# Expert scores applied to the activations of the second token half, with one PSUM bank for all its down products

**Trace summary.** The page is one execution under the profiler, slowest core; times in us unless marked ns, Lnnn a source line. Parts: engine busy times, 40 slices in busy tenths (PEclk is TensorE's granted clock), DMA queues, the critical chain, the costliest instruction groups (busy, mean ns, idle before and its releaser), DMA issues.

```text
span 236.5 us, 3389 instructions
## 1 busy us (share of the span) xinstructions
PE 202.1 (85%) x889; PEld 140.4 (59%) x889; DVE 197.0 (83%) x876; ACT 125.0 (53%) x221; POOL 35.5 (15%) x28
## 2 busy tenths in 40 slices
PE   7960667937887789989899999997998999999995
PEld 2850454625454558543355668675785688878874
DVE  5855798999999996995797886997699997999983
ACT  2650333687766544799200687874343565556650
POOL 8000000000000000006700100033432220222430
PEclk9997785996899999999999999999999999999999
DMA  6046699411121212000000000014477121311101
GB/s 245 5 139 149 150 404 368 137 48 59 40 68 33 69 35 72 17 3 0 1 0 0 3 0 0 1 55 131 146 207 182 42 91 63 119 44 44 54 37 44
DMA packets 14100, 19.56 MB, mean 83 GB/s; under 512 B 1722, under 2 KB 9466, under 8 KB 13826
## 3 DMA queue, kind: packets, MB, share of 16 engines
q1 hardware_dynamic: 13106, 18.42, 24.8%
q10 hardware_dynamic: 976, 0.93, 1.2%
HBM read 15.45 MB, written 3.87 MB: 82 GB/s over the span
## 4 chain that ended last, share of the span: by engine, by line
DVE 41%; PE 37%; DMA 7%; issue 7%; ACT 6%; DVEq 0%; ACTq 0%
DVE ring L887 10%; DVE mring L882 7%; PE bank L1332 7%; DVE mring L880 7%; PE bank L1334 7%; PE bank L1333 7%; DVE act_lo L1082 4%; DVE act L1067 4%; PE bank L1162 3%; DMA dist_dram<-DT 2%; PE bank L1315 2%; ACT signs L699 2%; DMA Dk<-dist_dram 2%; PE bank L1172 2%; PE bank L1316 2%
## 5 line engine op out<-in xcount | busy, mean ns | idle before, releaser
L1228 PE MATMUL bank<-ring,c 128*128 128x256 f32 (+2 forms) x80 | 27.9, 435 | 21.9 <-DVE ring L887 21.9
L744 ACT ACTIVATE silu<-bank 128x512 f32<-128x512 f32 x42 | 25.0, 598 | 28.7 <-PE bank L1334 28.7
L644 ACT ACTIVATE K<-bank,c 128x256 f16<-128x256 f32 (+2 forms) x40 | 17.6, 509 | 36.8 <-PE bank L1229 36.7
L1067 DVE TENSOR_TENSOR act<-silu,bank 128x512 f32<-128x512 f32 x42 | 28.7, 685 | 9.3 <-ACT silu L744 7.0
L887 DVE TENSOR_TENSOR_SCAN ring<-mring,Dk 128x33 f32<-128x33 f32 x142 | 32.2, 227 | 5.1 <-DMA Dk<-dist_dram 5.0
L1228 PEld LDWEIGHTS bank<-ring,c 128*128 128x128 f32 x80 | 15.1, 214 | 32.4 <-DVE ring L887 30.9
L1332 PE MATMUL bank<-xT_hi,gu_hi 128*128 128x512 f32 x82 | 32.9, 401 | 0.9 <-DVE act L1067 0.9
L1082 DVE TENSOR_TENSOR act_lo<-act,act_hi 128x512 fp32r<-128x512 f32 x42 | 33.1, 791 | 0.2 <-issue 0.2
L1333 PE MATMUL bank<-xT_lo,gu_hi 128*128 128x512 f32 x82 | 32.4, 396 | 0.0
L1334 PE MATMUL bank<-xT_hi,gu_lo 128*128 128x512 f32 x82 | 32.4, 395 | 0.0
L880 DVE TENSOR_TENSOR mring<-ring 128x32 f32<-128x32 f32 x142 | 27.4, 193 | 5.9
(11 more groups left out here) (199 smaller groups left out, 354.7 us busy)
## 6 DMA issues: line engine op xcount, KB each, us to landing
score_wide<-score_dram SPq DMA_DIRECT2D x16, 256.0 KB, 3.3
gu_w<-w_gu SPq DMA_DIRECT2D x1, 2688.0 KB, 11.6
sign_dram<-K SPq DMA_DIRECT2D x16, 128.0 KB, 1.7
dn_w<-w_down SPq DMA_DIRECT2D x1, 1344.0 KB, 14.9
score_mix<-score_dram SPq DMA_DIRECT2D x8, 160.0 KB, 3.3
Dk<-dist_dram SPq DMA_DIRECT2D x4, 260.0 KB, 4.5
masks<-sign_dram SPq DMA_DIRECT2D x15, 64.0 KB
dist_dram<-DT SPq DMA_DIRECT2D x3, 264.0 KB, 2.8
```

The costliest lines, as they stand in the source:

```text
L744: nc.scalar.activation(silu[:, v % 2, :], bank[v % 2][:], ACT.Silu).then_inc(silu_ready, 1)
L1067: product = nc.vector.tensor_tensor(out=act[:, v % 2, :], in0=silu[:, v % 2, :], in1=bank[2 + v % 2][:], op=ALU.mult)
L1228: mm(dst, orderly, left, start=True, stop=False)
```

**Timings so far.**

| what | value |
|---|---|
| time, median of 3 (lowest to highest) | 239.34 us (238.88 to 239.49) |
| the profiled execution: its time | 238.33 us |
| the profiled execution: its span | 236.5 us |
| TensorE matmul busy | 202.1 us (85%) |
| VectorE busy | 197.0 us (83%) |
| ScalarE busy | 125.0 us (53%) |
| GpSimd busy | 35.5 us (15%) |

**Task.**

```python
B, S, H, E, I, MAX_K, A_HID = (2, 256, 128, 8, 336, 6, 50)
...
mask = rank < sampled_k[..., None]
scores = jnp.where(mask, probs, 0.0).astype(hidden_states.dtype)
out = jnp.zeros_like(hidden_states)
for e in range(E):
    g = jnp.einsum('bsh,ih->bsi', hidden_states, gate_w[e])
    u = jnp.einsum('bsh,ih->bsi', hidden_states, up_w[e])
    y = jnp.einsum('bsi,hi->bsh', jax.nn.silu(g) * u, down_w[e])
    out = out + scores[..., e:e + 1] * y
...
x = x + jnp.tanh(g_ffn[0]) * _L0_ffn_ref(_layernorm(x, axis=-1), ...)
```

**Change tried.** In the second half every tile's activation is multiplied by its scores on VectorE, and all 21 down products are summed in PSUM bank 4. The eight scalings, the GpSimd sums and the copy of the mixed bank are left out there. At the end VectorE copies the bank to SBUF in two parts, and TensorE transposes them. For the last tile alone silu is computed once the gate product is there, and it is the silu that is multiplied by the scores, ahead of the product with up. The first half stays as it was.

```diff
-SCALE_FIRST = (0, UNITS - 3, UNITS - 2)
+SCALE_FIRST = (0,)
+WHOLE_BANK = 4
...
+WEIGHED = [v for v in range(V_TOTAL) if v >= V_HALF or v in MIX_TILES]
...
             def wide_load(u):
 
-                if u >= WIDE_RING:
+                if u - WIDE_RING >= EXPERTS:
+                    sp.wait_ge(act_ready, unit_tiles(u - WIDE_RING)[-1] + 1)
+                elif u >= WIDE_RING:
                     sp.wait_ge(scaled_ready, u - WIDE_RING + 1)
...
             def silu_tile(v):
-                sc.wait_ge(gu_psum, v + 1)
+                if v == V_TOTAL - 1:
+                    sc.wait_ge(last_gate_psum, 1)
+                else:
+                    sc.wait_ge(gu_psum, v + 1)
...
+            def weights_of(v):
+                h, e, m, w = tile_of(v)
+                if e == MIX:
+                    dve.wait_ge(mix_score_in[m], 16 * len(mix_pieces(m)) * (h + 1))
+                    return score_mix[:, m]
+                u = h * EXPERTS + e
+                dve.wait_ge(wide_in[u % WIDE_RING], 16 * (u // WIDE_RING + 1))
+                return score_wide[:, u % WIDE_RING, :]
+
             def product(v):
...
+                if v == V_TOTAL - 1:
+                    nc.vector.tensor_tensor(out=silu[:, v % 2, :], in0=silu[:, v % 2, :], in1=weights_of(v), op=ALU.mult).then_inc(last_weighed, 1)
+                    dve.wait_ge(last_weighed, 1)
+                    dve.wait_ge(gu_psum, V_TOTAL)
                 product = nc.vector.tensor_tensor(out=act[:, v % 2, :], in0=silu[:, v % 2, :], in1=bank[2 + v % 2][:], op=ALU.mult)
-                if tile_of(v)[1] == MIX:
+                if v in WEIGHED and v < V_TOTAL - 1:
                     product.then_inc(up_read, 1)
-                    dve.wait_ge(up_read, MIX_TILES.index(v) + 1)
-                    m = tile_of(v)[2]
-                    dve.wait_ge(mix_score_in[m], 16 * len(mix_pieces(m)) * (v // V_HALF + 1))
-                    product = nc.vector.tensor_tensor(out=act[:, v % 2, :], in0=act[:, v % 2, :],
-                                                      in1=score_mix[:, m], op=ALU.mult)
+                    dve.wait_ge(up_read, WEIGHED.index(v) + 1)
+                    product = nc.vector.tensor_tensor(out=act[:, v % 2, :], in0=act[:, v % 2, :], in1=weights_of(v), op=ALU.mult)
                 product.then_inc(act_ready, 1)
...
-            def scale_last(side):
...
+            def keep_whole(side):
+
+                own = slice(side * P * 2, (side + 1) * P * 2)
+                dve.wait_ge(down_psum, V_TOTAL)
+                nc.vector.tensor_copy(whole[:, own], bank[WHOLE_BANK][:, own]).then_inc(whole_kept, 1)
...
             def down(v):
...
+                if h:
+                    if v == V_HALF:
+                        pe.wait_ge(scaled_ready, EXPERTS - 1)
+                    split_mm(bank[WHOLE_BANK][:], dn_hi[:, w], dn_lo[:, w], act_hi[:, v % ACT_RING, :], act_lo[:, v % ACT_RING, :],
+                             v == V_HALF, v == V_TOTAL - 1).then_inc(down_psum, 1)
+                    return
...
-                if v == V_TOTAL - 1:
-                    pe.wait_ge(acc_ready, len(ADDS))
-                    pe.wait_ge(act_ready, V_TOTAL - 1)
-                    turn_into(acc[:, 1], start=True)
-            pe.wait_ge(scaled_ready, UNITS - 1)
-            turn_into(scaled[:, (UNITS - 2) % SCALED_RING])
+            pe.wait_ge(act_ready, V_TOTAL - 1)
             for side in range(2):
-                pe.wait_ge(scaled_ready, UNITS + side)
-                turn_into(scaled[:, (UNITS - 1) % SCALED_RING], (2 * side, 2 * side + 1), stop=True).then_inc(last_psum, 1)
+                pe.wait_ge(whole_kept, side + 1)
+                for b in (2 * side, 2 * side + 1):
+                    last = nc.tensor.transpose(bank[2 * side][:, b % 2 * P:(b % 2 + 1) * P], whole[:, b * P:(b + 1) * P], ident)
+                last.then_inc(last_psum, 1)
```

More of the change, by code:

```diff
@@ L138, in v_down @@
         at = max(at, v_down(v - 1))
-    if e != MIX and h * EXPERTS + e >= len(DOWN_BANKS):
-        at = max(at, v_scale(h * EXPERTS + e - len(DOWN_BANKS)) + 1)
+    if h == 0 and e != MIX and e >= len(DOWN_BANKS):
+        at = max(at, v_scale(e - len(DOWN_BANKS)) + 1)
     return at
@@ L145, in v_scale @@
 def v_scale(u):
-    at = max(v_down(unit_tiles(u)[-1]) + (0 if u == UNITS - 1 else 1), V_WIDE)
+    at = max(v_down(unit_tiles(u)[-1]) + 1, V_WIDE)
     return max(at, v_scale(u - 1) + 1) if u else at
-def v_mix(h):
-    return v_down(tiles_of(h, MIX)[-1]) + 1
+WEIGHED = [v for v in range(V_TOTAL) if v >= V_HALF or v in MIX_TILES]
+V_MIX = v_down(tiles_of(0, MIX)[-1]) + 1
+V_PART = max(v_scale(EXPERTS - 1), V_MIX) + 3
 V_LAST = V_TOTAL + 2
-def v_part(h):
-    return max(v_scale((h + 1) * EXPERTS - 1), v_mix(h)) + 3
 def summed(u):
-    return 0 < u % EXPERTS and u < UNITS - 2
+    return 0 < u < EXPERTS
 def mix_pieces(m):
@@ L176, in mix_pieces @@
     return pieces
-ADDS = sorted([(min(v_scale(u) + 1, V_TOTAL), u // EXPERTS, 0, u) for u in range(UNITS) if summed(u)]
-              + [(v_mix(h) + 1, h, 1, h) for h in range(HALVES)], key=lambda t: (t[1], t[0], t[2]))
+ADDS = sorted([(v_scale(u) + 1, 0, u) for u in range(EXPERTS) if summed(u)] + [(V_MIX + 1, 1, 0)])
 def added(kind, n):
-    return next(i + 1 for i, (at, h, k, which) in enumerate(ADDS) if (k, which) == (kind, n))
-def adds_through(h):
-    return sum(1 for entry in ADDS if entry[1] <= h)
+    return next(i + 1 for i, (at, k, which) in enumerate(ADDS) if (k, which) == (kind, n))
 C_IDENT, C_DIAG, C_BATCH, C_EARLIER, C_ORDER, C_FIRST, C_MINE, C_PICK, C_LANE = 0, 128, 144, 272, 336, 344, 345, 349, 357
@@ L322, in build @@
         scaled = sb("scaled", [P, SCALED_RING, HALF_TOKENS])
-        acc = sb("acc", [P, HALVES, HALF_TOKENS])
+        acc = sb("acc", [P, HALF_TOKENS])
+        whole = sb("whole", [P, HALF_TOKENS])
         result = sb("result", [P, TILES, DIM])
@@ L366, in build @@
         late_low_ready = sem("late_low_ready")
+        last_gate_psum, last_weighed, whole_kept = map(sem, ("last_gate_psum", "last_weighed", "whole_kept"))
         score_ready, scoreT_psum, scoreT_ready, score_stored = map(
@@ L532, in _ @@
                 for u in range(UNITS):
-                    if v_scale(u) == v:
+                    if v == (v_scale(u) if u < EXPERTS else unit_tiles(u)[0]):
                         wide_load(u)
@@ L565, in add_term @@
             def add_term(n):
-                at, h, kind, which = ADDS[n]
+                at, kind, which = ADDS[n]
                 if n:
                     pool.wait_ge(acc_ready, n)
-                pool.wait_ge(scaled_ready, h * EXPERTS + 1)
+                pool.wait_ge(scaled_ready, 1)
                 if kind:
-                    pool.wait_ge(mix_ready, h + 1)
+                    pool.wait_ge(mix_ready, 1)
                     term = mix_sum[:]
@@ L576, in add_term @@
                     term = scaled[:, which % SCALED_RING]
-                nc.gpsimd.tensor_tensor(out=acc[:, h], in0=acc[:, h], in1=term, op=ALU.add).then_inc(acc_ready, 1)
+                nc.gpsimd.tensor_tensor(out=acc[:], in0=acc[:], in1=term, op=ALU.add).then_inc(acc_ready, 1)
             pool.wait_ge(actor_ones, 1)
@@ L755, in _ @@
                     nc.scalar.activation(scoreT[:], bank[7][0:EXPERTS * TILES, 0:P], ACT.Copy).then_inc(scoreT_ready, 1)
[L756 to L761, removed]
+                if v == V_MIX:
+                    sc.wait_ge(down_psum, tiles_of(0, MIX)[-1] + 1)
+                    nc.scalar.activation(mix_sum[:], bank[7][:], ACT.Copy).then_inc(mix_ready, 1)
                 if v == V_TOTAL - 1:
@@ L1090, in scale @@
                     dve.wait_ge(acc_ready, added(0, u - SCALED_RING))
-                dst = scaled[:, u % SCALED_RING] if e else acc[:, h]
+                dst = scaled[:, u % SCALED_RING] if e else acc[:]
                 nc.vector.tensor_tensor(out=dst, in0=bank[DOWN_BANKS[u % 3]][:], in1=score_wide[:, u % WIDE_RING], op=ALU.mult)\
@@ L1119, in _ @@
             for v in range(V_LAST + 1):
-                for u in range(UNITS):
+                for u in range(EXPERTS):
                     if v == v_scale(u) and u in SCALE_FIRST:
@@ L1143, in _ @@
                     scores()
-                for u in range(UNITS - 1):
+                for u in range(EXPERTS):
                     if v == v_scale(u) and u not in SCALE_FIRST:
                         scale(u)
-                if v == v_part(0) + 1:
+                if v == V_PART + 1:
                     finish(0)
             for side in range(2):
-                scale_last(side)
+                keep_whole(side)
             for side in range(2):
@@ L1354, in gate_up @@
                 for part in range(2):
-                    if part and v - 2 in MIX_TILES:
-                        pe.wait_ge(up_read, MIX_TILES.index(v - 2) + 1)
+                    if part and v - 2 in WEIGHED:
+                        pe.wait_ge(up_read, WEIGHED.index(v - 2) + 1)
                     elif v >= 2:
```

(28 more changed lines are left out.)

**Estimate beforehand.** VectorE, at 2.14 us a tile against TensorE's 2.10, was to set the second half's pace. 3.4 us to tile 40, plus 0.6, less 0.5, made 3.5 lost; with some slack 242.5 us, 8 in 10 between 240.2 and 244.3.

**Outcome.** The kernel now needs 1.9% more time.

| | before | after |
|---|---|---|
| median of 5 runs | 238.92 us (238.80 to 239.49) | 243.51 us (243.22 to 244.71) |
| span of the profiled execution | 236.5 us | 242.6 us |
| tile 21's product to tile 40's | 39.25 us | 42.91 us |
| tile 40's product to tile 41's | 2.78 us | 3.50 us |
| tile 41's product to the span's end | 7.61 us | 7.76 us |

The kernel became slower: ratio 1.0189 with a 95% interval of 1.0159 to 1.022, 4.6 us. So the two traces are compared from that product on: 3.66 + 0.72 + 0.15 = 4.53 us, which is the measured loss.

A forecast was written before the change was run, and what follows sets the result against it.

The forecast's parts named there:

- The pace: Second half: three VectorE operations a tile take 2.14 us, more than TensorE's 2.10, so VectorE becomes the pacer.
- The waits between neighbours: VectorE, weighed tiles: weighing waits for its product, next product for the low part ahead, giving 2.14 us a tile.
- The collisions with GpSimd: Two first-half GpSimd sums still run beside VectorE at 187 to 193 us, adding 1.6 us for the two.
- The first half's result addition: Between the products of tiles 21 and 40: the first half's result addition adds 0.4 us.
- Tiles 21 to 40 together: Tile 40's product comes at 229.5 us where it was 226.1, 3.4 us later, collisions and result addition included.
- The last two tiles: Tile 40's weighing holds up its high part, low part and the last silu: 0.6 us added to 2.8.
- The end: Behind the last down product: turning a scaled term goes away, saving about 0.5 us by estimate.
- The slack: Whole kernel: part of the 3.5 us lost in sum may find slack, giving 242.5 us.
- The other side: TensorE's queue and lag hide VectorE's lateness; TensorE keeps 2.10 us, small stalls and end turnings vanish: 238.4 us; faster 0.12.

**Why the prediction was right, and where a term missed.**

The time after, 243.51 us, lies within 240.2 to 244.3 and the direction was slower, as forecast. In the second half VectorE now does three operations for each tile: a product (silu times up), a weighing (that times the scores) and a low part (the activation less its rounded high part, which ScalarE makes). The main cause is the one forecast: the weighing of the 15 full tiles (all but the last) makes VectorE, with 2.15 us a tile, slower than TensorE's 2.10 for a tile's nine matmuls. With those weighings alone left out, and the single bank and the score transfers kept, the kernel took 238.43 us where the kernel before took 238.44 on the same chip.

- **The pace.** Forecast: 2.14 us a tile, read off a pair of weighed tiles in the first half, against 2.10 for TensorE. Measured: 2.15. That 0.05 us a tile is small, 0.95 us over 19 tiles; it matters because a pacer never catches up. Before, VectorE came late out of the first half too and made up for it, with two operations for most tiles: from tile 21's product to tile 40's it took 39.25 us, 0.65 less than 19 times 2.10.
- **The waits between neighbours.** Forecast as the reason for 2.14 us: the weighing waits for its product, and the next product for the low part just ahead of it. With VectorE's order alone changed, so that the low part stands between product and weighing, a tile took 2.05 us and the kernel 241.74 us, 3.3 above the kernel before instead of 4.6.
- **The collisions with GpSimd.** Forecast 1.6 us for the first half's two last sums on GpSimd, which run beside VectorE at tiles 21 and 23; measured 0.70 and 1.01. The forecast rests on one low part stretched by 1.1 us in the kernel before, and 1.6 for two isn't worked out from it: the mechanism was right, but that the size came so close is in part luck. With the two sums left out the kernel stood 2.8 us above the kernel before instead of 4.6, and tiles 21 to 40 took 1.70 us less. The Trainium skill, page "SBUF — State Buffer", section "Summary: rules for kernel authors", states that when a VectorE operation has two SBUF inputs and a GpSimd operation reads SBUF, the second one to issue is blocked until the first finishes. The trace agrees to 0.15 us: the weighing at 194.13 us came 0.13 behind a sum of 1.29 and took 1.70, about the 1.16 that was left of the sum and its own 0.69. A product, which has one input in PSUM, took its usual 0.68 us in the kernel before although it started 0.34 behind a sum. These collisions cost time here only where VectorE leads. The kernel before had more of them: seven VectorE operations between the products of tiles 21 and 40 were stretched, to 0.91 to 1.82 us, 4.7 us in all above 0.69 each, and VectorE made that up. Three of them in its timeline:

```profile
187.45 1.51 DVE L1082 TENSOR_TENSOR act_lo<-act,act_hi 128x512 fp32r<-128x512 f32 x1
...
208.38 1.39 DVE L1073 TENSOR_TENSOR act<-act,score_mix 128x512 f32<-128x512 f32 x1
...
222.54 1.51 DVE L1082 TENSOR_TENSOR act_lo<-act,act_hi 128x512 fp32r<-128x512 f32 x1
```

- **The first half's result addition.** One more VectorE operation in one tile. Forecast 0.4 us; the tile that has it took 2.54 us instead of 2.15.
- **Tiles 21 to 40 together.** Forecast 3.4 us more; measured 3.66: about 1.6 from the pace (0.95 and the 0.65 that VectorE had made up before), 1.7 from the collisions and 0.4 from the addition.
- **The last two tiles.** Forecast 0.6 us more from product to product, since tile 40's weighing holds up what follows; measured 0.72 (3.50 instead of 2.78). Without that weighing the step was 2.83.
- **The end: the step that failed.** Forecast: 0.5 us gained, an estimate without a row, since no scaled term has to be turned to token order by matmuls with the identity (turnings) behind the last down product. Measured in the profiled run: 0.15 us lost. The work did go, but eight other turnings had also filled TensorE's wait ahead of that product, and they went too. Without them TensorE was idle for 1.83 us, the granted clock fell from 1.00 to 0.50, and the down products and transposes behind it ran slower. With matmuls that nobody reads put into that gap and behind the last down product the clock stayed at 1.00 and the end took 7.19 us instead of 7.76 (the trace shows this; the kernels' times lie too close together to). In the kernel without the full tiles' weighing the idle time was 1.57 us, the clock held through the transposes, and the end took 7.23. So about 0.4 us of the forecast gain, against 7.61 before, is there while the clock holds. Two more kernels had the same idle 1.83 us: without the two late sums the down matmuls kept 1.00 and the transposes met 0.73, and the end took 7.37 us; with VectorE's other order all of them met 0.50, and it took 8.23. In these kernels the end is the longer the more of its matmuls ran at the lower clock.
- **The slack.** The forecast took 0.3 us off the sum for slack. The traces show none: the three stretches lose 4.53 us, and the times 4.6.

The other side, in which TensorE's queue and the lag of three tiles hide VectorE's lateness, didn't come about: a lag shifts work once, but the lateness grew at every tile. TensorE's waits for the high parts that followed the weighings came to 7.8 us between 196.5 and 231.4 us, 5.7 of weight loads, which run beside matmuls, and 2.1 of matmuls; in the kernel before they came to 0.2 us between 196.3 and 226.2 us.

**What to carry to other kernels.**

Before work is moved onto an engine, add up its operations for one tile by starts, not durations, with the waits for the operation just ahead; if the sum passes the pacer's step, here 2.15 us against 2.10, the engine becomes the pacer, and each earlier loss that slack had hidden now counts in full. An independent operation put between two dependent ones took 0.10 us off each tile. Work that is taken away from a helper is worth what it cost the pacer: the 8.3 us of GpSimd bought nothing (without the full tiles' weighing the kernel only came back to its time before), while two sums that collided with the pacer cost 1.7 us. Where matmuls are removed close to the end, look at what TensorE's clock does in the gap that they leave.

**What the runs showed of the hardware.**

- A VectorE operation of 128x512 elements that waits for the one just ahead started 0.72 to 0.82 us behind it; with nothing to wait for, 0.60 to 0.61 us. The record of 0.69 us was the same for both. The Trainium skill, page "VectorE: DVE Perf Modes", section "The DRAIN you can't avoid", states of eight copies in a row that a semaphore after each cost nothing extra. This trace differs, with operations of two inputs in place of copies: each wait cost 0.12 to 0.21 us, and the measurement decides here.
- TensorE's granted clock fell to 0.50 close after 1.83 us without a matmul in the changed kernel. In the kernel without the two late sums the same 1.83 us was followed by three down matmuls at 1.00, and only the transposes met 0.73; with VectorE's other order the three met 0.50: the same gap does not always meet the same clock at once.
